# A recurrent block on eight cores: the set-up eased, and the gate and output products issued whole within each step

**Profiler page.** One profiled execution on the slowest core, in us unless ns is written; L12 is line 12 of the kernel. 1 busy time (PEld: TensorE's weight loads), 2 busy tenths in 40 slices (PEclk: granted clock), 3 DMA queues, 4 the chain that ended last, 5 costly groups with the idle time before them and its releaser, 6 DMA issues.

```text
span 245.5 us, 3729 instructions; the slowest of 8 cores (241.2 to 245.5 us)
## 1 busy us (share of the span) xinstructions
PE 226.0 (92%) x1258; PEld 174.4 (71%) x1258; DVE 157.5 (64%) x413; ACT 125.2 (51%) x215; POOL 103.7 (42%) x100
## 2 busy tenths in 40 slices
PE   7898999597799899999989899999999999998981
PEld 7785696464777677778778577777777777775771
DVE  3349978276275958575694757466395857668762
ACT  2682786813418697455351455547356555435420
POOL 6403400570355463650360893757295485041110
PEclk9999999779799999999999999999999999999998
DMA  6999999999818294949093585888979788770001
GB/s 141 305 256 377 294 191 299 350 333 325 314 37 335 100 402 128 363 151 392 13 368 139 186 330 158 358 223 308 323 271 374 220 338 248 284 324 3 1 4 51
DMA packets 10263, 59.02 MB, mean 240 GB/s; under 512 B 1862, under 2 KB 2398, under 8 KB 3454
## 3 DMA queue, kind: packets, MB, share of 16 engines
q1 hardware_dynamic: 9614, 57.95, 68.3%
q0 software_dynamic: 624, 0.77, 1.0%
HBM read 57.73 MB, written 0.66 MB: 238 GB/s over the span
## 4 chain that ended last, share of the span: by engine, by line
PE 56%; DMA 16%; issue 12%; ACT 5%; POOL 5%; DVE 4%; SPq 1%; POOLq 0%; ACTq 0%
PE bank L1042 20%; PE bank L1099 13%; DMA ring<-in_w_gate 12%; PE bank L1061 4%; PE bank L1063 3%; POOL g_lo L422 3%; PE bank L1062 3%; DMA ring<-in_w_bc 3%; PE bank L1089 3%; PE bank L1118 3%; PE bank L1128 2%; PE bank L1054 2%; DVE acc L701 2%; POOL y L550 1%; PE bank L1167 1%
## 5 line engine op out<-in xcount | busy, mean ns | idle before, releaser
L701 DVE SCALAR_TENSOR_TENSOR acc<-bank,taps,acc 128x128 f32<-128x128 f32 (+2 forms) x240 | 86.0, 358 | 58.9 <-ACT acc L568 52.1
L1042 PEld LDWEIGHTS bank<-xt,ring 128*128 128x128 f32 x640 | 85.1, 195 | 20.2 <-issue 13.2
L1042 PE MATMUL bank<-xt,ring 128*128 128x132 f32 (+2 forms) x640 | 90.3, 288 | 4.9 <-DMA ring<-in_w_hs 2.1
L568 ACT ACTIVATE acc<-bank,taps 128x128 f32<-128x128 f32 (+2 forms) x80 | 36.7, 460 | 64.4 <-PE bank L1042 64.0
L422 POOL TENSOR_TENSOR g_lo<-ring,g_hi 128x1024 fp32r<-128x1024 f32 x24 | 56.5, 2374 | 6.5 <-ACT g_hi L415 6.5
L550 POOL TENSOR_TENSOR y<-y,sgate 128x512 f32<-128x512 f32 x15 | 19.0, 1270 | 84.9 <-DVE y L900 62.5
L1099 PE MATMUL bank<-ring,yt 128*128 128x512 f32 x112 | 52.6, 592 | 0.0
L415 ACT ACTIVATE g_hi<-ring 128x1024 fp32r<-128x1024 f32 x24 | 25.2, 1052 | 22.6 <-DMA ring<-in_w_gate 22.6
L1099 PEld LDWEIGHTS bank<-ring,yt 128*128 128x128 f32 x112 | 19.5, 190 | 13.6 <-issue 13.4
L1061 PE MATMUL bank<-g_hi,x_hi 128*128 128x512 f32 x48 | 21.1, 439 | 2.2 <-issue 1.6
L1054 PE MATMUL bank<-ring,xt 128*128 128x512 f32 x40 | 20.2, 642 | 0.5 <-DMA ring<-in_w_gate 0.5
(11 more groups left out here) (179 smaller groups left out, 226.0 us busy)
## 6 DMA issues: line engine op xcount, KB each, us to landing
ring<-in_w_gate SPq DMA_DIRECT2D x16, 1024.0 KB, 6.7
ring<-in_w_hs SPq DMA_DIRECT2D x16, 1024.0 KB, 10.7
ring<-in_w SPq DMA_DIRECT2D x16, 1024.0 KB, 8.7
ring<-in_w_bc SPq DMA_DIRECT2D x4, 1024.0 KB, 19.1
ring<-in_w_base SPq DMA_DIRECT2D x1, 1024.0 KB, 25.7
wra_s<-in_w_ra SPq DMA_DIRECT2D x1, 272.0 KB, 16.6
xs<-in_x_win SPq DMA_DIRECT2D x1, 256.0 KB, 3.2
wdt_s<-in_w_dt SPq DMA_DIRECT2D x1, 256.0 KB, 4.3
```

The costliest lines, as they stand in the source:

```text
L568: act.activation(acc_slot(s, t), tile_bank(s, t)[:, HALO:HALO + reach(t) + CH], ACT.Identity, bias=s.taps[:, t, KC:NTAP], scale=s.taps[:, ...
L701: dve.scalar_tensor_tensor(out=a, in0=tile_bank(s, t)[:, older:older + reach(t) + CH], scalar=s.taps[:, t, k:k + 1], in1=a, op0=ALU.mult, ...
L1042: mm = pe.matmul(tile_bank(s, t)[:, 0:width], w[:, k, jj * P:(jj + 1) * P], s.xt[:, k, WIN - width:WIN], start=(k == 0), stop=(k == KD - 1))
```

**Old kernel.**

| | before |
|---|---|
| median of three runs | 248.13 us |
| profiled execution, its own time | 247.22 us |
| its span on the slowest core | 245.5 us (cores: 241.2 to 245.5) |
| TensorE busy | 226.0 us, 92% |
| VectorE busy | 157.5 us, 64% |
| ScalarE busy | 125.2 us, 51% |
| GpSimd busy | 103.7 us, 42% |
| moved | 59.02 MB, mean 240 GB/s |
| chain that ended last | PE 56%, DMA 16%, issue 12% |

**Computes.**

```python
xn = layernorm(x)                                        # x: 1 x 1024 x 512
gate, hBC, dt = split(xn @ in_proj_w.T)                  # 8192 | 8192 + 2048 | 128
hs, B, C = split(silu(causal_conv4(hBC) + conv_b))       # 128 heads of 64; 8 groups of 128
dt = softplus(dt + dt_bias); A = -exp(A_log)
y = recurrence(hs * dt, A * dt, B, C) + D * hs           # chunks of 128 tokens
y = y * silu(gate)
y = y * rsqrt(mean over each group of 1024 (y*y) + EPS) * norm_weight
s = y @ out_proj_w.T
combine = top-2 softmax of xn @ W_router.T
ffn = silu(xn @ W_base.T + b_base + 2 * lora(xn, combine))
out = x + s * ffn
```

**Patch.** In the set-up, the reciprocal of w1 is made by VectorE instead of by ScalarE's Exp; VectorE's steps of the chain stand ahead of the convolutions of tile 0; four copies into exp_r go from ScalarE to GpSimd, and two mask transfers go behind the row transfers; nw_t, bias_row and lora_b are loaded behind the tenth ring item and res behind the fourteenth; some ScalarE and VectorE work of the first step is reordered. In each step, the gate product is issued whole behind the first projection (it was half behind the first and half behind the third), and the output product whole behind the third (it was half behind the second and half behind the fourth), ahead of turn_y. The last quad is scaled, gated, turned and multiplied in two halves, and its output product alternates between the two halves of the columns.

```diff
         PREV, OWN, TURNED, GATE = bank[2], bank[3], bank[4], bank[5]
+        LAST_TURNED = (TURNED, PREV)
         OVER = RA_BANK[0:1, 3 * P:3 * P + 1]
...
         V_W = V_Z + 1
-        V_DT = V_W + 4
+        V_DT = V_W + 5
         V_SUMS = V_DT + 6
...
                     sp.dma_start(s.d_all[:], d_row.to_broadcast([P, H])).then_inc(tables_in, 16)
-            sp.dma_start(nw_t[:], norm_t).then_inc(late_in, 16)
-            sp.dma_start(bias_row[:], b_base.to_broadcast([P, D])).then_inc(late_in, 16)
-            sp.dma_start(lora_b[:], w_lora_b).then_inc(late_in, 16)
-            sp.dma_start(res[:], x_win[OWN0:WIN]).then_inc(late_in, 16)
             for n in range(RING, len(ITEMS)):
                 load(n)
+                if n == RING + 2:
+                    sp.dma_start(nw_t[:], norm_t).then_inc(late_in, 16)
+                    sp.dma_start(bias_row[:], b_base.to_broadcast([P, D])).then_inc(late_in, 16)
+                    sp.dma_start(lora_b[:], w_lora_b).then_inc(late_in, 16)
+                if n == RING + 6:
+                    sp.dma_start(res[:], x_win[OWN0:WIN]).then_inc(x_in[1], 16)
             for half in range(2):
...
             pool.wait_ge(masks_made, 8)
-            pool.dma_start(exp_l[0:MASK_ROWS], s.pair[:].unsqueeze(1).to_broadcast([MASK_ROWS, WBLK, CH])).then_inc(rows_in, 16)
-            pool.dma_start(exp_r[0:MASK_ROWS].rearrange("r i b h l -> r (i b h) l"),
-                           s.later[:].unsqueeze(1).to_broadcast([MASK_ROWS, 4 * BLOCK, CH])).then_inc(rows_in, 16)
+
+            for i in range(2):
+                for b in range(2):
+                    pool.tensor_copy(exp_r[MASK_ROWS:ROWS, i, b],
+                                     s.pick[MASK_ROWS:ROWS].unsqueeze(2).to_broadcast([ROWS - MASK_ROWS, BLOCK, CH])
+                                     ).then_inc(picked, 1)
+                    pool.wait_ge(picked, 2 * i + b + 1)
 
...
                     pool.dma_start(exp_l[r0:r0 + NPART, :, :], neg[h, NPART * half:NPART * (half + 1)]).then_inc(rows_in, 16)
+            pool.dma_start(exp_l[0:MASK_ROWS], s.pair[:].unsqueeze(1).to_broadcast([MASK_ROWS, WBLK, CH])).then_inc(rows_in, 16)
+            pool.dma_start(exp_r[0:MASK_ROWS].rearrange("r i b h l -> r (i b h) l"),
+                           s.later[:].unsqueeze(1).to_broadcast([MASK_ROWS, 4 * BLOCK, CH])).then_inc(rows_in, 16)
             pool.wait_ge(x_hi_done, 1)
...
                     g = (q - 4) // 2
-                    pool.wait_ge(late_in, 64)
+                    pool.wait_ge(x_in[1], 32)
                     pool.wait_ge(share_made, g + 1)
...
             first_tap(1)
-            act.wait_ge(act_step, 5)
-            act.activation(inv_w[:], lw[:], ACT.Exp, scale=-1.0).then_inc(act_step, 1)
             first_tap(2)
             first_tap(3)
-            first_tap(4)
             act.wait_ge(v, V_CS)
             act.activation(cs_own[:], cs_own[:], ACT.Exp).then_inc(act_step, 1)
+            first_tap(4)
             first_tap(5)
...
             act.activation(ex[:], ex[:], ACT.Exp).then_inc(route_exp, 1)
-            act.wait_ge(pick_made, 1 + 2 * NPART)
-            for i in range(2):
-                for b in range(2):
-                    act.activation(exp_r[MASK_ROWS:ROWS, i, b],
-                                   s.pick[MASK_ROWS:ROWS].unsqueeze(2).to_broadcast([ROWS - MASK_ROWS, BLOCK, CH]),
-                                   ACT.Copy).then_inc(picked, 1)
+            act.wait_ge(tables_in, 32)
             gate_silu(2)
+            first_tap(BCT)
             act.activation(x_hi[:], s.xt[:, :, OWN0:WIN], ACT.Copy).then_inc(x_hi_done, 1)
 
-            act.wait_ge(tables_in, 32)
             for q in range(STEPS):
...
                 for jj in range(QT):
-                    if live(q):
+                    if live(q) and (q or jj):
                         first_tap(BCT + q * QT + jj)
...
                         side_exp(2 * (q - 1) + jj // 2)
+                gate_silu(gate_at(q))
                 if q == 2:
...
                     act.activation(ffn[:], ffn[:], ACT.Silu).then_inc(ffn_done, 1)
-                gate_silu(gate_at(q))
 
...
             step_of(dve.scalar_tensor_tensor(out=az[:], in0=w1[:], scalar=-1.0, in1=u[:], op0=ALU.add, op1=ALU.subtract))
-            conv(0)
-            dve.wait_ge(act_step, 6)
+            step_of(dve.reciprocal(inv_w[:], w1[:]))
             after_last()
             step_of(dve.tensor_tensor(az[:], az[:], inv_w[:], ALU.mult))
-            more_tap(1, 0)
+            conv(0)
+            dve.wait_ge(act_step, 5)
             after_last()
             step_of(dve.tensor_tensor(az[:], lw[:], az[:], ALU.subtract))
+            more_tap(1, 0)
             more_tap(1, 1)
...
             assert done == V_TOTAL
-            dve.wait_ge(act_step, 8)
+            dve.wait_ge(act_step, 7)
             step_of(dve.tensor_tensor(u[:, before], u[:, before], dth[:, before], ALU.mult))
...
 
-            def gate_last(p):
-                a = y[:, p % 2, :]
-                dve.wait_ge(y_done, p + 1)
+            def last_quad():
+
+                p = NQ - 1
+                halves = [slice(half * QW // 2, (half + 1) * QW // 2) for half in range(2)]
+                dve.wait_ge(own_turned, p + 1)
+                dve.wait_ge(coef_step, COEF_MADE)
+                for half, c in enumerate(halves):
+                    hs = slice(p * QH + half * QH // 2, p * QH + (half + 1) * QH // 2)
+                    dve.tensor_tensor(heads_of(y[:, p % 2, c]), heads_of(OWN[:, c]),
+                                      coef[:, hs].unsqueeze(2).to_broadcast([P, QH // 2, HP]), ALU.mult).then_inc(y_done, 1)
                 dve.wait_ge(gate_taken, gate_no(p))
                 dve.wait_ge(gated, p)
-                dve.tensor_tensor(a, a, sgate[:, p % NSG, :], ALU.mult).then_inc(gated, 1)
+                for half, c in enumerate(halves):
+                    dve.wait_ge(y_done, p + 1 + half)
+                    dve.tensor_tensor(y[:, p % 2, c], y[:, p % 2, c], sgate[:, p % NSG, c], ALU.mult).then_inc(gated, 1)
+                dve.wait_ge(out_psum, p - 1)
+                for half in range(2):
+                    js = slice(half * QT // 2, (half + 1) * QT // 2)
+                    dve.wait_ge(y_turned, p + 1 + half)
+                    dve.tensor_tensor(yt[:, p % 2, js], LAST_TURNED[half][:, 0:QW // 2].rearrange("c (j t) -> c j t", j=QT // 2),
+                                      nw_t[:, p, js].unsqueeze(2).to_broadcast([P, QT // 2, CH]), ALU.mult).then_inc(yt_done, 1)
+                dve.wait_ge(gated, p + 2)
+                dve.bn_stats(ystats[:, p, :], y[:, p % 2, :]).then_inc(stat_step, 1)
 
...
                 dve.wait_ge(y_turned, p + 1)
-                dve.wait_ge(late_in, 64)
+                dve.wait_ge(late_in, 48)
                 if p >= 2:
...
                     causal_g(0)
+                    causal_g(1)
+                    diag_g(0)
                 if live(q):
...
                 if q == 0:
-                    causal_g(1)
-                    diag_g(0)
                     diag_g(1)
                     take_flag()
-                if live(p):
+                if live(p) and p < NQ - 1:
                     own_wide(p) if is_wide(p) else own_fast(p)
                 if p == NQ - 1:
-                    gate_last(p)
+                    last_quad()
                 if q >= 3 and q % 2 == 1:
...
                     off_wide(p)
-                if p == NQ - 1:
-                    take_y(p)
-                    stats_of(p)
-                elif live(p):
+                if live(p) and p < NQ - 1:
                     stats_of(p)
...
                         pe.wait_ge(mix_copied, 1)
-                        pe.wait_ge(late_in, 64)
+                        pe.wait_ge(late_in, 48)
                         pe.matmul(GATE[:], s.hmix_t[:], lora_b[:], start=False, stop=True).then_inc(gate_psum, 1)
...
                         pe.wait_ge(yt_done, p + 1)
+                    if p == NQ - 1 and jj == 2:
+                        pe.wait_ge(yt_done, p + 2)
                     for n in range(2):
-                        half, j = divmod(2 * jj + n, QT)
+                        if p == NQ - 1:
+                            half, j = jj % 2, 2 * (jj // 2) + n
+                        else:
+                            half, j = divmod(2 * jj + n, QT)
                         if p % 2 == 0 and j == 0:
...
                 mm.then_inc(y_turned, 1)
+
+            def turn_last_y():
+                p = NQ - 1
+                pe.wait_ge(yt_done, p)
+                for half in range(2):
+                    pe.wait_ge(gated, p + 1 + half)
+                    for j in range(QT // 2):
+                        c = (half * QT // 2 + j) * P
+                        mm = pe.transpose(LAST_TURNED[half][:, j * P:(j + 1) * P], y[:, p % 2, c:c + P], ident[:])
+                    mm.then_inc(y_turned, 1)
 
...
```

(19 more changed lines are left out.)

**Effect.** Slower: a run takes 5.0% more time than it did.

The kernel became slower: 1.050 times the time of before, 95% interval 1.043 to 1.058; I had forecast 243.5 us and faster. Its undisturbed executions took 259.0 and 259.5 us, those of before 245.3 to 248.1 us. (In some executions of any of these kernels the cores of one die or of both are granted less clock, so the median of 273.68 us over six runs is not to be set against before, and on the chip of the first four experiments nearly every execution was of this kind, those of the kernel before too.)

The account below looks back on a forecast made before the run. TensorE was taken to set the pace mid-kernel, so gains come only where it waits: 2.5 + 0.8 + 1.0 = 4.3 us, plus about 0.3 us; 248.1 - 4.6 = 243.5 us, range 240.0 to 247.3.

Parts of the forecast that it names:

- There the change only reorders products whose sum stays the same, so it can give nothing.: Mid-kernel, 64 us from 142 us on: TensorE busy for all 64.0 us, so reordering wins nothing there.
- The strongest way to the other side: Each of 11 steps: GpSimd's low halves late for the whole gate product, 1 us each, about 254.5 us; slower by over 2%: 0.06.
- the 0.8 us that I expected back: Two wide steps: output product no longer ahead of in-chunk product, y finished earlier, VectorE and GpSimd sooner, about 0.8 us.
- The 1.6 us that I had read as one wait: After the set-up: TensorE waits 1.6 us at the first split gate product; about 0.8 us expected back.
- The end of the set-up, 2.5 us: TensorE's wait for hmix_t: earlier gate block, and whole gate product filling idle time with 1.72 us of matmul; 2.5 us.
- 0.8 and perhaps 1 us more: Set-up transfers: res leaving the queue ahead of the gate block gives 0.8 us, perhaps 1 us more without late loads.
- The tail, 1.0 us: End of kernel: last quad in halves removes the 0.9 us wait for yt; 1.0 us with its shorter chain.
- forecast 4.6 us: Whole kernel: total gain, 4.3 us from set-up, wide steps and tail plus about 0.3 us for small waits.

Follow-up runs that it names:

- the first four experiments: Changed kernel: output product back in halves (1.007), gate silu before fourth tap (1.0124), whole output product behind fourth projection (1.021); kernel before: output product whole (1.067).

**Why the prediction was wrong.**

The time went the other way: 1.050 of before, where I had forecast 243.5 us. The main cause is that half of the output product was taken away from behind the fourth projection of every step. With that product alone put back in its two places the changed kernel took 1.011 of before (1.003 to 1.019). The kernel before with that product alone made whole took 1.067 (1.051 to 1.084); it ran where most cores were granted less clock, so that its size is not to be set against the 1.050 to the last per cent. The times of turn_own on core 0 show where the time lies (us; core 0 ran undisturbed in all four, the last two on another chip; turn_own of step 2 has half a gate product more, 1.4 us, ahead of it where the gate product is whole, in the columns "after" and "output put back"):

| stretch | before | after | output put back | both put back |
|---|---|---|---|---|
| start to turn_own of step 2 | 72.75 | 71.81 | 71.72 | 73.47 |
| steps 2 to 7, with the wide ones | 66.41 | 69.05 | 68.70 | 65.87 |
| steps 7 to 13 | 64.43 | 70.71 | 64.37 | 64.83 |
| steps 13 to 16 | 27.51 | 29.91 | 26.39 | 27.51 |
| to the end | 12.30 | 12.22 | 11.92 | 11.92 |
| span | 243.4 | 253.7 | 243.1 | 243.6 |

**"There the change only reorders products whose sum stays the same, so it can give nothing."** This sentence on the 64 us from 142 us on is the step that failed. It is true that a TensorE busy for 64.0 of 64.0 us can win nothing by another order; that it can lose nothing I took along unsaid. Full busy time says that every wait is covered, not by how much. Between the fourth projection of a step and the next gate product ScalarE needs about 2.4 us: tap 0.46, table load 1.28 in every other step, silu 0.61. TensorE had 1.72 + 0.90 = 2.62 us to do meanwhile and kept 0.90 us. A step went from 10.7 us to 11.1 and 12.5 us by turns: 70.71 instead of 64.43 us for six steps. I named the gate bank's other inputs as the danger, and did not follow what releases the bank itself. With only the silu moved ahead of the fourth tap in ScalarE's program, TensorE was busy for 60.00 of 60.00 us and the kernel took 1.012 of before (1.007 to 1.018). The last steps, without a gate product, lost in the same manner: turn_own waits for the quad's silu behind tap and convolution, 4.1 us where it was 1.0.

The order of the engine's own queue is part of this. The Trainium skill (PSUM — Partial Sum Buffer, section Engine vs sequencer instructions) says that ScalarE's queue is strictly first in, first out. The trace agrees: the gate's silu had its input some 8 us earlier (the gate product had ended by 168.6 us, the silu began at 177.67) and still ran behind a tap whose input came last.

**The strongest way to the other side**, that GpSimd's low halves come too late for a whole gate product, had the wrong wait for the main loss: in the changed kernel those cost 1.2 us in two steps, not 1 us in each of eleven. In the wide steps its mechanism was there, and **the 0.8 us that I expected back** from them did not come. The 1.6 us that I had read as one wait at the first split gate product are two waits of 0.8 us, one behind each wide step, and what ends them is GpSimd's first low half; they stayed. With the output product in its old places and the gate product whole, the two wide steps take 17.25 and 16.26 us; with both in halves 15.74 and 14.88 us, as before. In each TensorE waits 0.6 to 0.7 us for y and 0.7 us for the second low half. The whole gate product moves 1.4 us of matmul from behind turn_own to ahead of it, so that GpSimd begins with y 0.6 and 0.4 us later in the step, while TensorE reaches turn_y as early as before and asks for the second low half two projections sooner. Over the eight cores' median spans on one chip (243.4 to 244.8 us in four executions against 242.3 and 242.7) the whole gate product costs about 2 us. With the output product whole too, the same two steps took 15.87 and 14.56 us on core 0, so that this cost and that of the output product do not simply add there.

**The end of the set-up, 2.5 us.** Its mechanism was right as far as it went: at the median over the cores ScalarE took the awaited block 1.7 us earlier than before (59.0 against 60.7 us; I had 0.8 and perhaps 1 us more), with a spread from 3.1 us earlier to 1.1 later, and the gate product ran in the time that had been a wait. But the wait did not go: TensorE waited for hmix_t 0.2 to 3.7 us, median 1.7, where it had been nothing to 2.6. With both products put back, TensorE reached turn_own of step 2 at a median of 72.5 us over the cores, against 72.2 us before. It waited 4.1 to 7.1 us, instead of at most 2.6 us, and then ran at about half clock for some 4 us. In the changed kernel the half clock fell on some cores, core 0 among them, into the whole gate product within the wait and the clock was full again afterwards (10.2 us from one turn_own to the next); on cores 3, 4 and 7 it came behind it (11.2 to 11.9 us). Core 0 is 0.9 us ahead at turn_own of step 2, with 1.4 us more of gate product done.

**The tail, 1.0 us.** The wait for yt fell from 0.9 to 0.5 us. From the last turn_own to the end it took 12.2 us instead of 12.3, and 11.9 us with the steps as before: the term was 0.1 to 0.4 us. Half of that wait was won and the rest of the chain was not shorter: from the first matmul of the last product to VectorE's last instruction it took 4.75 us (249.02 to 253.77), before 4.67 us (236.88 to 241.55).

In sum, by the median spans of the cores: the set-up and the tail gave nothing that can be told (242.3 and 242.7 us against 241.7 to 243.1 us of the kernel before on the same chip); the whole gate product cost about 2 us (to 244.8 us in the profiled execution), and the whole output product behind the third projection 10.2 more (to 255.0 us, on the first chip). The last is a difference of two kernels that both have the whole gate product. Of the forecast 4.6 us nothing that can be told was won, but that alone would have left the kernel at the time of before; what made it slower is the lost cover.

**What to carry to other kernels.**

Work that is issued on the busiest engine between "A done" and "B needed" hides the other engines' path from A to B, and a busy share of 100% does not show how much of it is needed. Before moving such work, list what each later instruction waits for, bank releases included, and add up that path with its place in the other engine's queue: here 2.4 us behind a cover of 2.6 us. If the cover has to go, first move the releasing instruction ahead of what it does not need; here that alone brought the step back to 10.7 us on a core at full clock, and the kernel from 1.050 to 1.012 of before.

Work brought forward in front of a wait that a transfer ends only lengthens the wait, and a longer wait can cost clock behind it: here 2.3 us on core 0.

**What the runs showed of the hardware.**

A wait of 7.1 us was followed by four microseconds at a granted clock of 0.54, that is almost wholly the lower of its two levels (1.2 GHz); after one of 1.0 us the clock stayed at 1.00 (2.4 GHz). The stretch behind it went from 10.23 to 12.54 us. The Trainium skill (TensorE: Matmul & The Clock Gate, section What's actually happening) says that a gate on TensorE's clock lets through a share of its pulses by how busy the engine has lately been; both rows agree with that.

Loading a table took 1.28 us at every switch between ScalarE's square root and its silu, and the silu began 1.29 us after the load had begun (176.38 and 177.67 us). The Trainium skill (ScalarE: Activation LUTs, section What ACT_TABLE_LOAD costs) gives 1.283 us for the load, which the trace confirms, and about 1.38 us of draining on top. No such pause is in this trace: the tap ahead of the load began at 175.90 and took 0.46 us, and the load began 0.02 us after its end. By the page's sum the wait would, as an estimate, have been some 1.4 us longer in every other step; the measurement decides.
